# Two attention layers of a graph network: three stages a layer turned into one stream over a ring of gathered groups

### What does this kernel compute?

```python
def layer2(x, src, dst, W, a_src, a_dst):                 # 4 heads of 32
    h = einsum('ni,hio->nho', x, W)
    e = leaky_relu(einsum('nho,ho->nh', h, a_src)[src] + einsum('nho,ho->nh', h, a_dst)[dst], 0.2)
    e_max = maximum(segment_max(e, dst), 0)
    exp_e = exp(e - e_max[dst])
    alpha = exp_e / (segment_sum(exp_e, dst)[dst] + 1e-10)
    return segment_sum(alpha[..., None] * h[src], dst)

def layer3(nodes, edges, ...):
    e_att = nodes[src] @ Ws + Ws_b + edges @ We + We_b
    logits = mish(e_att + nodes[dst] @ Wr + Wr_b) . attn_w + attn_b      # per head
    w = exp(logits - segment_max(logits, dst)[dst]);  w = w / segment_sum(w, dst)[dst]
    return segment_sum(w * e_att, dst)

x = layernorm(x + layer0(...)); x = layernorm(x + layer1(...))
x = layernorm(x + layer2(...)); x = layernorm(x + layer3(...))
```

### What was edited?

The six stages of the two attention layers become two calls of one function. It walks over the 98 groups once: in step i the group i is gathered into one of 14 slots of a ring, group i-1 gets its destination product, i-2 and i-3 their scores, and group i-12 or i-13 is weighted and summed, while the softmax goes by chunks of 7 groups (7168 edges, laid out as 112 rows of 256: 28 rows for each of 4 heads) in between. The sums and the scale of the destination that is open at a chunk's border are carried over and the accumulator's column is rescaled when its maximum has moved. The gathered rows and the scores no longer pass through DRAM. In layer 3 the destination's projection stays in the value that is weighted, and is subtracted once per node, through a table `left` that the node stage before makes. The masks for the scans are made once in another layout and kept in DRAM. In the setup the one-hots of the block number are made by VectorE in one comparison, where GpSimd and ScalarE made them in three operations.

Excerpts; in the new function only new and kept lines are shown.

```diff
+SLOTS = 14
+CG = 7
+CT = CG * GT
+NCH = NG // CG
+ROW = 2 * P
+CR = CT * P // ROW
+SR = HEADS * CR
...
+def over_ring(eng, body, tail):
+    for i in range(SLOTS):
+        body(Place(0, i))
+    with eng.Fori(1, NG // SLOTS) as turn:
+        for i in range(SLOTS):
+            body(Place(turn, i))
+    for i in range(tail):
+        body(Place(NG // SLOTS, i))
...
+                    eng.tensor_tensor(ohi[:, t.slot], bcast(iota_b[:, 0:NB], 1, GT), bcast(hi[:, cols], 2, NB),
+                                      ALU.is_equal).then_inc(hot, 1)
...
-                def one_hots(step):
-                    t = step.ago(0)
-                    wait_pos(pool, hot_hi, 2 * t.n - 3)
-                    pool.tensor_tensor(off[:, t.slot], bcast(iota_b[:, 0:NB], 1, GT), bcast(hi[:, bass.ds(t.n * GT, GT)], 2, NB),
-                                       ALU.subtract).then_inc(off_ok, 1)
-                over_groups(pool, one_hots, 0)
...
+                        mine = left[s % 2]
+                        if s > 1:
+                            eng.wait_ge(saved[s % 2], 16 * (s // 2))
+                        do(eng.tensor_tensor(view(mine), rows_of(g.recv[:, cols(s)]), bcast(g.ranked[:, blocks(s)], 2, F), ALU.mult))
+                        do(eng.tensor_tensor(view(mine), x[:, blocks(s), :], view(mine), ALU.subtract))
...
         with nc.sbuf_tensor("xe", [P, RB, F + HEADS], F32) as g.xe:
-            attention_scores(nc, g, d)
-            segment_softmax(nc, g, d, 2)
-            weighted_sums(nc, g, d, 2)
+            attention(nc, g, d, 2)
             node_stage(nc, g, d, 2)
-        edge_attention(nc, g, d)
-        segment_softmax(nc, g, d, 3)
-        weighted_sums(nc, g, d, 3)
+        attention(nc, g, d, 3)
         node_stage(nc, g, d, 3)
...
+def attention(nc, g, d, layer):
...
+        W = F + HEADS if layer == 2 else F
+        table = d["table_heads"] if layer == 2 else d["table"]
+        soft, mix = (8, 12) if layer == 2 else (9, 13)
+        floor, eps = (0.0, ALPHA_EPS) if layer == 2 else (-BIG, 0.0)
+        acc_b = g.recv if layer == 2 else sb("acc_b", [P, RW])
+        V = [sb(f"V{i}", [P, GT * W]) for i in range(SLOTS)]
...
+                def step(p):
+                    if (t := p.group(0)) is not None:
+                        pool.wait_ge(idx_in[t.pair], 16 * (t.half + 1))
+                        wait_pos(pool, msg_ok, t.n - SLOTS + 1)
+                        pool.sem_inc(go, 1)
+                        for k in range(GT):
+                            pool.indirect_dma_start(V[t.slot][:, k * W:(k + 1) * W], None, table,
+                                                    bass.IndirectOffsetOnAxis(ap=idx[t.pair][:, k:k + 1], axis=0)).then_inc(V_in[t.slot], 16)
...
+                    if layer == 3 and (t := p.group(1)) is not None:
+                        block0 = load_ints(nc, PE, g.block0, t.n, NB - 1)
+                        eng.wait_ge(ef_in[t.pair], 16 * (t.half + 1))
+                        eng.wait_ge(hotT_ok, 2 * t.n + 2)
+                        wait_pos(eng, X_ok, t.n - 1)
+                        for k in range(GT):
+                            eng.matmul(Xp[t.pair][:, P * k:P * k + P], ef[t.pair][:, P * k:P * k + P], we[:, :], start=True, stop=False)
+                            for b in range(2):
+                                ins = eng.matmul(Xp[t.pair][:, P * k:P * k + P], hotT[t.pair][:, b, P * k:P * k + P],
+                                                 g.recv[:, bass.ds(block0[k] * F + F * b, F)], start=False, stop=(b == 1))
+                        ins.then_inc(sum_ps, 1)
...
+                    if (t := p.group(mix)) is not None:
                         eng.wait_ge(msg_ok, t.n + 1)
                         eng.wait_ge(hot_ok, t.n + 1)
+                        if (before := p.group(mix + 1)) is not None:
+                            eng.wait_ge(added, adds_through(before))
                         for k in range(GT):
+                            ins = eng.matmul(win[:, P * k:P * k + P], msg[:, P * k:P * k + P], hot[t.pair][:, P * k:P * k + P],
                                              start=True, stop=True)
...
+                def add_windows(p):
+                    if (t := p.group(mix + 1)) is not None:
+                        rank0 = load_ints(nc, DVE, g.rank0, t.n, N)
+                        so_far = adds_through(t) - GT
+                        if t.j == 0:
+                            eng.wait_ge(carry_ps, 2 * t.chunk + 2)
+                            wait_pos(eng, added, so_far - 2)
+                            for sums in (g.acc, acc_b):
+                                cols = bass.ds(rank0[0], 1)
+                                eng.tensor_tensor(sums[:, cols], sums[:, cols], scale_ps, ALU.mult).then_inc(added, 1)
+                        eng.wait_ge(win_ok, t.n + 1)
                         for k in range(GT):
                             sums, cols = (g.acc, acc_b)[k % 2], bass.ds(rank0[k], P)
+                            wait_pos(eng, added, so_far + k - 1)
...
+                def edge_sums(p):
+                    if (t := p.group(2)) is not None:
+                        eng.wait_ge(sum_ps, t.n + 1)
+                        eng.wait_ge(V_in[t.slot], 16 * GT * (t.turn + 1))
+                        eng.tensor_tensor(V[t.slot][:, :], Xp[t.pair][:, :], V[t.slot][:, :], ALU.add).then_inc(X_ok, 1)
+                def edge_logits(p):
+                    if (t := p.group(3)) is not None:
+                        r = rr[t.pair][:, :]
+                        eng.wait_ge(mish_ok, 5 * t.n + 5)
+                        eng.scalar_tensor_tensor(r, r, -0.5, V[t.slot][:, :], ALU.add, ALU.mult).then_inc(Y_ok, 1)
+                        eng.wait_ge(Y_ok, 2 * t.n + 1)
+                        heads = r.rearrange("p (k f) -> p k f", f=HD)
+                        if (k := p.chunk(soft + 4)) is not None:
+                            eng.wait_ge(alpha_ps, k.c + 1)
+                        eng.tensor_tensor(heads, heads, bcast(aw_ps, 1, GT * HEADS), ALU.mult).then_inc(Y_ok, 1)
+                        eng.wait_ge(Y_ok, 2 * t.n + 2)
+                        wait_pos(eng, score_ok, t.n)
+                        eng.tensor_reduce(lg[:, :], r.rearrange("p (k f) -> p k f", f=HD), AX.X, ALU.add).then_inc(lg_ok, 1)
+                        eng.wait_ge(lg_ok, t.n + 1)
+                        if t.j == 0:
+                            wait_pos(eng, logits_ps, t.chunk - 1)
+                        eng.tensor_scalar(chunk_scores(t).rearrange("p j (q h) -> p j q h", h=HEADS),
+                                          lg[:, :].rearrange("p (q j h) -> p j q h", j=2, h=HEADS), ab[:, 0:1], None, ALU.add).then_inc(score_ok, 1)
...
+                def weigh(p):
+                    if (t := p.group(mix)) is not None:
+                        eng.wait_ge(alpha_ps, t.chunk + 1)
+                        wait_pos(eng, win_ok, t.n)
+                        values = V[t.slot][:, :].rearrange("p (k w) -> p k w", w=W)[:, :, 0:F].rearrange("p k (h f) -> p k h f", h=HEADS)
+                        eng.tensor_tensor(msg[:, :].rearrange("p (k h f) -> p k h f", k=GT, h=HEADS), values,
+                                          bcast(weights_ps[:, t.side, GT * t.j:GT * t.j + GT, :], 3, HD), ALU.mult).then_inc(msg_ok, 1)
+                def places(p):
+                    if (t := p.group(0)) is not None:
+                        eng.wait_ge(rel_in[t.pair], 16 * (t.half + 1))
+                        if (old := p.group(2)) is not None:
+                            eng.wait_ge(read_hotT, old.n + 1)
+                        for b, place in enumerate((g.iota_col, g.iota_col2)):
+                            eng.tensor_scalar(hotT[t.pair][:, b, :], rel[t.pair][:, :], place[:, 0:1], None, ALU.is_equal).then_inc(hotT_ok, 1)
+                def run_max(k):
+                    eng.wait_ge(masks_in, 80 * (k.c + 1))
+                    eng.wait_ge(logits_ps, k.c + 1)
+                    soft_op(k, 1, eng.tensor_tensor_scan(both[:, 0, :], RESET_S, logits, -BIG, ALU.add, ALU.max))
+                    soft_op(k, 2, eng.tensor_tensor_scan(both[:, 1, ::-1], RESET_L[:, ::-1], logits[:, ::-1], -BIG, ALU.add, ALU.max))
...
+                def share(k):
+                    eng.wait_ge(carry_ps, 2 * k.c + 2)
+                    pick(k, 25)
+                    soft_op(k, 27, eng.scalar_tensor_tensor(both[:, 0, :], PRE, carry[:, 0:1], both[:, 0, :], ALU.mult, ALU.add))
+                    soft_op(k, 28, eng.scalar_tensor_tensor(both[:, 1, :], SUF, carry[:, 1:2], both[:, 1, :], ALU.mult, ALU.add))
+                    done(k, 28)
+                    soft_op(k, 29, eng.scalar_tensor_tensor(total[:, :], both[:, 0, :], eps, both[:, 1, :], ALU.add, ALU.add))
+                    done(k, 29)
+                    soft_op(k, 30, eng.tensor_tensor(total[:, :], total[:, :], w[:, :], ALU.subtract))
+                    done(k, 30)
+                    soft_op(k, 31, eng.reciprocal(total[:, :], total[:, :]))
```

(171 more changed lines are left out.)

596 lines of the change are left out of this document (208 added, 388 removed).

### What does the profiler show before the change?

The page is one execution under the profiler, slowest core; times in us unless marked ns, Lnnn a source line. Parts: engine busy times, 40 slices in busy tenths (PEclk is TensorE's granted clock), DMA queues, the critical chain, the costliest instruction groups (busy, mean ns, idle before and its releaser), DMA issues. The chain is left out here.

```text
span 6825.7 us, 92793 instructions
## 1 busy us (share of the span) xinstructions
PE 4168.5 (61%) x22399; PEld 3393.6 (50%) x22400; DVE 3912.9 (57%) x6492; ACT 3003.9 (44%) x4664; POOL 4449.3 (65%) x3736
## 2 busy tenths in 40 slices
PE   5166666656888888884646666615545666662452
PEld 3133333335666666663546666614535666662452
DVE  9389999964555555553411111155555777777455
ACT  5188888832444444441100000008923555552793
POOL 8567777753888888884077777704537777772355
PEclk5589888866888888886555555559967888886897
DMA  0276667642555555554345555514415555552442
GB/s 9 63 224 217 214 215 217 213 123 72 91 96 91 91 93 94 91 91 74 83 108 128 132 131 130 129 54 138 142 37 149 170 176 173 174 173 66 127 144 68
DMA packets 970772, 855.36 MB, mean 125 GB/s; under 512 B 135880, under 2 KB 822240, under 8 KB 970714
## 3 DMA queue, kind: packets, MB, share of 16 engines
q1 hardware_dynamic: 733370, 592.34, 28.9%
q0 software_dynamic: 197568, 223.52, 18.3%
q10 hardware_dynamic: 39776, 38.80, 1.8%
HBM read 612.60 MB, written 241.73 MB: 125 GB/s over the span
## 5 line engine op out<-in xcount | busy, mean ns | idle before, releaser
L1140 POOL DMA_INDIRECT sums<-fs_total_b,fs_to_b x392 | 625.1, 1595 | 120.0 <-issue 102.1
L1140 POOL DMA_INDIRECT sums<-fs_total_a,fs_to_a x392 | 617.3, 1575 | 119.7 <-issue 93.2
L431 POOL DMA_INDIRECT G_a<-in_x,idx_a x392 | 407.0, 1038 | 193.3 <-issue 129.6
L1617 POOL TENSOR_TENSOR ws_msg_a<-ws_V_a,scores 128x1024 f32<-128x1024 f32 x98 | 187.4, 1912 | 515.4 <-DMA ws_V_a<-rows 321.8
L431 POOL DMA_INDIRECT ea_G_a<-table,ea_idx_a x392 | 411.9, 1051 | 141.0 <-issue 130.2
L431 POOL DMA_INDIRECT G_b<-in_x,idx_b x392 | 414.6, 1058 | 124.1 <-issue 124.1
L1534 ACT COPY sm_stage<-psA 112x896 f32<-112x896 f32 x2 | 1.8, 906 | 1094.0 <-PE psA L1514 1094.0
L1274 PE MATMUL psA<-xe,as_hotT_b 128*128 x1568 | 342.2, 355 | 209.8 <-DVE as_e L1289 209.8
L431 POOL DMA_INDIRECT as_G_a<-table_heads,as_idx_a x392 | 375.3, 958 | 130.5 <-issue 118.9
L431 POOL DMA_INDIRECT ea_G_b<-table,ea_idx_b x392 | 376.8, 961 | 119.4 <-issue 119.4
L431 POOL DMA_INDIRECT as_G_b<-table_heads,as_idx_b x392 | 374.2, 955 | 119.5 <-issue 119.2
(11 more groups left out here) (411 smaller groups left out, 13069.4 us busy)
## 6 DMA issues: line engine op xcount, KB each, us to landing
ws_V_a<-rows SPq DMA_DIRECT2D x98, 512.0 KB
ws_V_b<-rows SPq DMA_DIRECT2D x98, 512.0 KB
dist_a<-in_ew SPq DMA_DIRECT2D x49, 512.0 KB
dist_b<-in_ew SPq DMA_DIRECT2D x49, 512.0 KB
ef_a<-in_ef SPq DMA_DIRECT2D x49, 512.0 KB
ef_b<-in_ef SPq DMA_DIRECT2D x49, 512.0 KB
rows<-rows_sb_a SPq DMA_DIRECT2D x49, 512.0 KB
rows<-rows_sb_b SPq DMA_DIRECT2D x49, 512.0 KB, 5.7
```

The costliest lines, as they stand in the source:

```text
L431: pool.indirect_dma_start(rows[t.slot][:, k * width:(k + 1) * width], None, table, bass.IndirectOffsetOnAxis(ap=idx[t.slot][:, k:k + 1], a ...
L1140: pool.indirect_dma_start(d["sums"][k % NA], bass.IndirectOffsetOnAxis(ap=to[t.slot][:, k:k + 1], axis=0), total[t.slot][:, P * k:P * k + ...
L1617: pool.tensor_tensor(msg[t.slot][:, :].rearrange("p (k h f) -> p (k h) f", h=HEADS, f=HD), V[t.slot][:, :].rearrange("p (k h f) -> p (k h) ...
```

### How fast was the old version?

| | |
|---|---|
| median of 3 runs | 6823.67 us (6816.05 to 6825.52) |
| the profiled execution, its own time | 6827.43 us |
| its span in the trace | 6825.7 us |
| busy over the span: PE, DVE, ACT, POOL | 4168.5, 3912.9, 3003.9, 4449.3 us |
| layer 2, from the window rows of the trace: gather and scores | about 3400 to 4470 us, granted TensorE clock 0.50 |
| layer 2: softmax; weighted sums | about 4470 to 4610; 4610 to 4985 us, clock 1.00 in the latter |
| layer 2's node stage | about 4990 to 5145 us |
| layer 3: gather and scores | about 5145 to 6195 us, clock about 0.82 |
| layer 3: softmax; weighted sums | about 6195 to 6345; 6345 to 6725 us |

### What did the forecast say?

Layer 2 was taken as near GpSimd's issue with TensorE close, layer 3 as bound by VectorE: 6824 - 350 - 195 - 45 + 25 = 6259, plus 30 for handshakes, predicted 6290 us, range 6110 to 6460.

### Faster or slower?

The edit saved 9.9% of the run time.

The kernel takes 6149.01 us (median of 4 runs, 6142.93 to 6151.53) against 6822.75 us before (4 runs): a ratio of 0.9013, 95% interval 0.8997 to 0.9028. The profiled execution spans 6149.7 us, 676.0 less than before's 6825.7.

What follows compares the result with a forecast made beforehand.

Steps and rivals of the forecast that it cites:

- side costs: Outside the attention layers: the residual table in the node stage and the stored masks cost 25 us.
- a margin of 30: On the whole kernel: 30 us added to the sum of 6259 for handshakes not seen in it.
- Layer 2, said to save 350 us: Layer 2: 1050 us of groups, 56 of first gathers and 130 of tail make 1235 against about 1585.
- the period of 10.7 us: Layer 2, per group: GpSimd issues in 10.3 us, TensorE gets close; period put at 10.7, 1050 us in all.
- The tail after the last gather: Layer 2's end: 130 us, from 14 serial steps of about 7.5 us and two last softmaxes.
- Layer 3, said to save 195 us: Layer 3: VectorE becomes the bound at 13.2 us a group; 1294 plus 100 of fill and tail, about 1390.
- eight additions: Layer 3, VectorE work per group: 8 x 0.289 = 2.3 us.
- Register loads: Layer 3, VectorE work per group: 0.75 us.
- The softmax: Layer 3, VectorE work per group: 1.7 us, an estimate with scans of 256 and 32 operations a chunk.
- The setup's one-hots, said to save 45 us: Setup: one-hots lose GpSimd as rival, 1840 ns for 1024 bf16 elements against about 1.1 us, saving 45 us.
- The other side: Both layers: VectorE's waits through TensorE and ScalarE hardly overlap, 15 us a group, about 6860 us; slower given 0.04.
- the weighted sums before at 3.8 us a group: Attention layers before the change: third of three serial stages of about 1585 us together, at 3.8 us a group.

### Why was the prediction right in sum, and which terms were off?

The prediction said 6290 us, in a range of 6110 to 6460; 6149 came. The direction and the mechanism held, and the saving was 674 us where 534 were said. The two attention layers saved 685 us where 545 were said, the setup 27 us less than said, side costs were 13 more, a margin of 30 was not needed, and 11 us came from code that is the same. That these cancel in part is luck, and so is the nearness of layer 3's sum, as shown below. Point by point:

**Main cause.** The gain is overlap: each attention layer ran gather, softmax and weighted sums one after the other, 1594 and 1581 us, and now runs them beside each other, 1163 and 1327 us. In layer 2 the gathers take what they took (999 us before, 1010 after), and what comes behind the last of them falls from 534 to 91 us; in layer 3 they take 1038 and 1207, and the rest falls from 543 to 120. The bytes that no longer pass through DRAM are not the cause: with each group's rows stored and copied again in DRAM, and more traffic than before the change, the kernel took 6162.89 us, 0.26% more. This was the assumption of the prediction and it held. Two parts of the change serve the overlap and no run has them alone. The weighting left GpSimd, where it took 1.9 us a group; added to the 10.3 us of gathers, that would make 12.2 us a group in layer 2, some 187 us more (an estimate). And layer 3 makes one sum of 1.22 us a group on VectorE where it made two; as three added operations of 1.65 us a group, ahead of the weighting, made layer 3 167 us longer, that is worth about 120 us, again an estimate.

**Layer 2, said to save 350 us, saved 432.** Right that GpSimd's issue of gathers bounds it: 10.29 us a group after, 10.3 before, and GpSimd waited 2.1 us in 800 for anything but its own issue. Mis-sized was first the period of 10.7 us, put above GpSimd's because TensorE was seen as a near tie. TensorE is busy 722 us of 800, 9.3 us a group, but it never holds the gathers back; its granted clock rose from 0.50 to 0.59 and the 16 destination products (a group's one-hots times the destinations' values) went from 7.0 to 5.6 us a group (274.8/49). That is 40 us (1050 said, 1009.5 measured). The tail after the last gather was said to be 130 us, 14 steps of 7.5 and two softmaxes, and was 91: another 39. Layer 2 has 13 such steps, and with the softmaxes in them they take 6.5 us each, before a last sum of 6.8. The first gathers took 62 us where 56 were said, and the layer before took 1594 where 1585 were said.

**Layer 3, said to save 195 us, saved 254.** Said was that VectorE becomes the bound at 13.2 us a group, 12.6 of work and 0.6 of waits. Measured in the steady part are 12.65 us, 10.6 of work and 2.0 of idle time. Both terms were off, in opposite directions. The work was too large: eight additions were counted as 8 x 0.289 = 2.3 us, but they start 0.21 us apart and take 1.7. Register loads were put at 0.75 us of work; what can be theirs is idle time ahead of the additions that waits for nothing the profile shows, 28.5 us in 900 or 0.4 a group. The softmax was put at 1.7 us and adds about 1.4: a step without it has 9.2 us of work. The waits were too small: VectorE weights a group, makes two one-hots in 1.4 us, and then adds the window product (weighted rows times one-hots, on TensorE), which takes 3.3 us from the weighting on. That the work was 2.0 us too large and the waits 1.4 too small, so that the period came out 0.55 us off, is luck. That this order costs time is shown by moving the weighting ahead of the edge work, with the same work: 6069.91 us, 1.2% less than the changed kernel, VectorE's wait for that product down from 97.4 to 40.0 us in 900. And by its converse: three more VectorE operations of 1.65 us a group together cost 184 us ahead of the weighting (6346.33 us in all) and 83 us behind the one-hots (6242.12), where they fill part of the wait. So "VectorE is the bound" is half right: what sets layer 3's period is VectorE's in-order work plus its waits, of which the part of TensorE's product that nothing covers is 1.4 us of 2.0. Over the whole layer the gathers take 1207 us, 12.3 a group, as the first ones go at GpSimd's pace (10.4) while the ring fills, and the tail takes 120.

**The setup's one-hots, said to save 45 us, saved 18 at most.** The step that failed is a term that the prediction doesn't name. Without GpSimd beside it VectorE's comparison of 1024 elements did fall from 1840 to 1214 ns, close to the 1.1 us said. But the comparison of the block number, 556 ns, moved to VectorE, and the two together start anew every 1.62 us (98 times from 29.6 to 187.1), against 1.82 us for the one comparison before. The Trainium skill, "SBUF — State Buffer", section "Who interferes with whom", says that a VectorE instruction with two SBUF inputs contends with a GpSimd instruction that reads SBUF; the 1840 ns beside GpSimd's subtraction and 1214 ns without it agree.

**Side costs, said to be 25 us, were 38.** 16.6 in the node stage that makes the residual table, 12.5 where the masks are made and stored (25 was said for these two), 9.2 in the last node stage, which now loads that table (not foreseen). The 30 us added for unseen handshakes had no counterpart as an extra: the waits are in the 12.65 us.

**The other side.** A stream that hardly overlaps, at 15 us a group in both layers and 6860 us, was far off in layer 2 (10.29) and 2.3 us a group away in layer 3 (12.65).

**A reading.** The prediction has the weighted sums before at 3.8 us a group. That is the whole stage, 375 us over 98 groups; in the steady windows that it points to, GpSimd weights 82 groups in 300 us, 3.7 us each. Nothing in the sum hangs on it.

Open is what moved layers 0 and 1 by 11.4 us, whose code is the same.

### What carries over to other kernels?

Stages in a row that each have another engine as their bound are worth running as one stream: the new period is at least that of the fullest engine (layer 2 came to it, 10.3 us; layer 3 had 10.6 us of work in a period of 12.65). To size it, take the busy time of windows (a union), not a count times the mean of one, where instructions overlap. Then look at the order within a step: an in-order engine that starts a product on a neighbour and soon after consumes it pays for the part that nothing covers, and here work cost its full time or half of it by the place where it stood. When work is moved off an engine to lift contention, add what it costs where it goes.

### What did the runs show of the hardware?

- Additions of 128x128 on VectorE last 289 ns each and start 0.21 us apart when they alternate between two accumulators. The Trainium skill, "VectorE: DVE Perf Modes", section "Two Vector instructions with no wait between them", says that a held instruction starts only when every earlier one has finished; these are not held that way, as all start at partition 0, and the trace agrees that such additions start before the earlier one has finished.
- Another 308 MB of DRAM traffic, and a DMA share of 0.71 in place of 0.36 in layer 2, left GpSimd's issue at 622 gathers in 800 us; layer 3 grew by 17 us (1327.4 to 1344.2).
- TensorE's granted clock was 1.00 (2.4 GHz) in the weighted sums before (4650 to 4950 us), with the engine busy 167 us in 300, and 0.59, mostly the level of 1.2 GHz, in layer 2 after, with it busy 722 us in 800. The busier stretch had the lower clock.
